# Attention: the first head group's exponentials taken by ScalarE straight from the scores' bank

## The edit

For the first of the four groups VectorE no longer subtracts. Its maxima are written negated, and ScalarE reads the scores from the PSUM bank and takes the exponential with the negated maximum as bias; as a bias is one value a partition and the maximum is one a row and head, this is four calls of 114x114, in place of one of 114x456. The factor 1/4 moves from the exponential to the copy of the queries. Groups 1 to 3 keep their subtraction, and an exponential without the factor.

```diff
-                act.activation(q_sb, A[:, 0:EC * T].rearrange("p (c t) -> p c t", c=EC), ACT.Copy)\
+                act.activation(q_sb, A[:, 0:EC * T].rearrange("p (c t) -> p c t", c=EC), ACT.Copy,
+                               scale=float(DK) ** -0.5)\
                    .then_inc(q_copied, 1)
...
+                def exponentiate_scores():
+                    act.wait_ge(max_done, NG * f + 1)
+                    if not early(f, 1):
+                        act.wait_ge(pT_ps, NG * (f - 1) + 1)
+                    for h in range(HG):
+                        ins = act.activation(probs[:, 0, h, :], bank[2][0:T, h * T:(h + 1) * T], ACT.Exp,
+                                             bias=smax[:, 0, h:h + 1])
+                    ins.then_inc(exp_done, 1)
+
                 def exponentiate(g):
-                    act.wait_ge(shifted, NG * f + g + 1)
-                    act.activation(probs[:, g, :, :], probs[:, g, :, :], ACT.Exp, scale=float(DK) ** -0.5)\
-                       .then_inc(exp_done, 1)
+                    act.wait_ge(shifted, (NG - 1) * f + g)
+                    act.activation(probs[:, g, :, :], probs[:, g, :, :], ACT.Exp).then_inc(exp_done, 1)
...
-                    exponentiate(0)
+                    exponentiate_scores()
...
-                                      AX.X, ALU.max).then_inc(max_done, 1)
+                                      AX.X, ALU.max, negate=(g == 0)).then_inc(max_done, 1)
...
-                    if g == 0 and not early(f, 1):
+                    if g == 1 and not early(f, 1):
                         dve.wait_ge(pT_ps, NG * f)
...
-                    subtract_largest(0)
```

## What the kernel has to compute

```python
attn = jnp.einsum('bhqd,bhkd->bhqk', q, k) * DK ** (-0.5)      # 16 heads, DK = 16
attn = jnp.where(mask, -jnp.inf, attn)
attn = jax.nn.softmax(attn, axis=-1)
out = jnp.einsum('bhqk,bhkd->bhqd', attn, v)
...
h = h + _L0_attn_ref(_layernorm(h, axis=-1), L0_attn_w_attn, L0_attn_w_proj)
h = h + _L0_ffn_ref(_layernorm(h, axis=-1), ...)
```

## Where the time went without the edit

| | before |
|---|---|
| time, median of 3 runs | 374.13 us (373.35 to 374.8) |
| the profiled execution's own time | 374.77 us |
| its span in the trace | 372.6 us |
| TensorE matmul busy | 340.5 us (91%) |
| VectorE busy | 280.1 us (75%) |
| ScalarE busy | 208.1 us (56%) |
| GpSimd busy | 110.6 us (30%) |
| the chain that ended last, TensorE's share | 75% |
| the same, VectorE's share | 7% |
| the same, ScalarE's share | 5% |
| mean granted TensorE clock | 0.979 |

### One profiled run, no edit

The page is one execution under the profiler, slowest core; times in us unless marked ns, Lnnn a source line. Parts: engine busy times, 40 slices in busy tenths (PEclk is TensorE's granted clock), DMA queues, the critical chain, the costliest instruction groups (busy, mean ns, idle before and its releaser), DMA issues.

```text
span 372.6 us, 9667 instructions
## 1 busy us (share of the span) xinstructions
PE 340.5 (91%) x3302; PEld 301.3 (81%) x3302; DVE 280.1 (75%) x570; ACT 208.1 (56%) x502; POOL 110.6 (30%) x192
## 2 busy tenths in 40 slices
PE   4979989999999999999975899999999999999991
PEld 2657677888888888888853799999999999999991
DVE  1866679998998999888997347356877877878860
ACT  1481366777666666666662253354755656656540
POOL 5542522222222222231003302404324325234221
PEclk9999999999999999999996699999999999999998
DMA  7471079910000000000006577847556557463000
GB/s 190 148 244 45 22 229 350 341 57 26 25 23 24 25 25 25 25 25 27 27 28 256 186 289 270 289 142 257 187 162 249 202 183 266 158 235 110 29 2 0
DMA packets 24349, 50.33 MB, mean 135 GB/s; under 512 B 2130, under 2 KB 14587, under 8 KB 24195
## 3 DMA queue, kind: packets, MB, share of 16 engines
q1 hardware_dynamic: 20699, 41.56, 33.4%
q0 software_dynamic: 2816, 7.64, 6.2%
q10 hardware_dynamic: 808, 0.79, 0.7%
HBM read 43.78 MB, written 6.62 MB: 135 GB/s over the span
## 4 chain that ended last, share of the span: by engine, by line
PE 75%; DVE 7%; ACT 5%; DMA 5%; issue 4%; POOL 1%; DVEq 1%; POOLq 0%; ACTq 0%
PE bank L1077 16%; PE bank L1089 11%; PE bank L895 7%; PE bank L967 6%; DMA rows_room<-token_rows,from_row 5%; PE bank L1102 5%; PE bank L990 4%; PE bank L1041 4%; PE bank L834 4%; PE bank L901 3%; PE bank L1048 3%; PE bank L1006 3%; ACT experts L635 3%; PE bank L815 2%; ACT w_ring L726 2%
## 5 line engine op out<-in xcount | busy, mean ns | idle before, releaser
L1077 PE MATMUL bank<-blkT,w_ring 128*128 128x128 f32 x704 | 84.8, 280 | 0.0
L1077 PEld LDWEIGHTS bank<-blkT,w_ring 128*128 128x128 f32 x704 | 83.3, 197 | 0.2
L782 ACT ACTIVATE rows_room<-bank,b1T 128x128 f32<-128x128 f32 x176 | 49.7, 366 | 28.9 <-PE bank L1077 28.9
L772 ACT ACTIVATE w_up<-experts 128x1024 fp32r x34 | 34.1, 1050 | 36.7 <-PE bank L1089 33.4
L732 ACT ACTIVATE w_ring<-w_ring 114x456 f32<-114x456 f32 x64 | 36.3, 582 | 27.7 <-DVE w_ring L1462 27.6
L565 POOL DMA_INDIRECT rows_room<-token_rows,from_row x22 | 22.9, 1042 | 77.8 <-DVE blk_out L1612 71.7
L1455 DVE TENSOR_REDUCE smax<-bank 114x4 f32<-114x456 f32 x64 | 38.7, 626 | 4.1 <-PE bank L990 3.5
L507 POOL TENSOR_TENSOR rs<-mv,eps 114x1 f32<-114x1 f32 (+1 forms) x31 | 5.9, 190 | 115.1 <-DVE mv L1538 96.3
L1599 DVE TENSOR_TENSOR w_low<-experts,w_up 128x1024 fp32r<-128x1024 f32 x34 | 40.0, 1218 | 0.0
L1089 PE MATMUL bank<-w_up,act_up 128*128 128x256 f32 x136 | 39.9, 293 | 0.0
L573 POOL DMA_INDIRECT out_dram<-blk_out,to_row x22 | 28.8, 1311 | 37.1 <-DVE blk_out L1612 31.9
(11 more groups left out here) (179 smaller groups left out, 625.2 us busy)
## 6 DMA issues: line engine op xcount, KB each, us to landing
w_ring<-in_L_ffn_w_dram SPq DMA_DIRECT2D x22, 1024.0 KB, 5.0
experts<-in_L_ffn_w_dram SPq DMA_DIRECT2D x8, 1024.0 KB, 12.0
token_rows<-work SPq DMA_DIRECT2D x16, 228.0 KB
experts<-in_x_dram SPq DMA_DIRECT2D x3, 576.0 KB, 6.8
rows_room<-in_txt_dram SPq DMA_DIRECT2D x1, 1232.0 KB
attn_w<-in_L_ffn_b_dram SPq DMA_DIRECT2D x1, 1024.0 KB, 8.7
experts<-in_L_tok_W_proj_dram ACTq DMA_DIRECT2D x2, 384.0 KB, 5.7
experts<-in_L_attn_w_attn_dram SPq DMA_DIRECT2D x1, 768.0 KB, 4.5
```

Of the source, the lines that this page charges most:

```text
L772: act.activation(w2_up[:, part, :], w2_sb[:, bass.ds(e, 1), part, :], ACT.Copy)\
L782: ins = act.activation(actT[:, par, c, :], bank[2 * par + c // 4][:, c % 4 * 128:(c % 4 + 1) * 128], ACT.Gelu, bias=b1T[:, bass.ds(e * FC ...
L1077: ins = pe.matmul(bank[2 * par + n][:, j * 128:(j + 1) * 128], w1_now[:, slot, c, f * 128:(f + 1) * 128], blkT[:, par, c, :], start=(c == ...
```

## Timing with the edit

Run time stayed within half a per cent, down by 0.36%.

| | before | after |
|---|---|---|
| time, median of 20 runs each | 374.74 us (373.07 to 375.58) | 372.88 us (372.02 to 375.06) |
| ratio after / before | | 0.9964, 95% interval 0.9951 to 0.9977 |
| span of the profiled execution | 372.6 us | 370.3 us |
| VectorE busy | 280.1 us | 272.8 us |
| ScalarE busy | 208.1 us | 216.8 us |

The account below looks back on a forecast made before the run. TensorE was taken to bound the ordinary steps, VectorE's subtraction to stand in the chain in three: 3 x 0.54 = 1.6 us, less a little for TensorE, some 1.4 us, giving 372.7 us, range 371.2 to 374.3.

Parts of the forecast that it names:

- Ordinary steps: Some thirteen steps where the chain of waits runs on TensorE; an earlier group 0 moves nothing, about zero gain.
- The first two steps: TensorE has no second norm or logits there; group 0's subtraction stands in the chain with 0.54 us each, nearly all returned.
- Step 15, with the router's work: The router's work on VectorE sets the pace; removing group 0's subtraction there gives back nearly all of 0.54 us.
- A little is lost where TensorE is the next limit: In the three gaining steps, TensorE as next limit takes a little of 1.6 us, leaving some 1.4 us.
- A call of 114 columns: Group 0's exponential on ScalarE: 0.25 us a call, four in 1.0 to 1.2 us in place of 0.58, in idle time.
- The way to slower: At 0.55 us a call ScalarE's queue slips; group 3's transposes wait 0.25 us in 14 steps; slower by over 0.5%: 0.06.

## Afterwards

### Why the prediction was right, and where a term was mis-sized

The prediction was 372.7 us, 1.4 less; measured were 372.88 us and a ratio of 0.9964 (0.9951 to 0.9977), 1.35 us less. The main cause: in three of the sixteen steps that make scores (the first two and step 15) group 0's subtraction, 0.54 us each, stood in VectorE's part of the chain that sets the end, and it is gone. With the new path in those three steps alone and the old one in the other thirteen, the kernel took 374.17 us against 375.01, a ratio of 0.9971 (0.9950 to 0.9992), and its steps had the lengths of the whole change. These lengths repeat from kernel to kernel: the first two steps took 6.96 or 6.97 and 9.01 us in the four kernels with the new path there, and 7.50 and 9.53 or 9.54 in the four without it.

The place of the gain was foreseen; that its size was hit to 0.05 us is in part luck. The interval is 0.86 to 1.84 us, the two medians differ by 1.86, and 372.7 was reckoned from 374.13 us, the median of three runs of a kernel whose median over twenty is 374.74.

- *Ordinary steps give nothing, because TensorE sets their pace and group 0's softmax is early.* Held. The stretch of steps 2 to 14 took 124.15 us before and 124.14 after, with 5.45 us less work on VectorE. With the new path in these steps alone the ratio was 0.9996 (0.9977 to 1.0016). The first exponentials end 0.86 us earlier within the step; ScalarE then waits for TensorE's queries and transposes. Its wait for TensorE before the copies of the transposes rose from 3.2 to 11.0 us over the stretch.
- *The first two steps give back 0.54 us each.* Held: 0.53 and 0.52. In the second of them the whole chain now lies on TensorE, so that a further cut on VectorE would bring nothing there.
- *Step 15, with the router's work, gives 0.54 us.* Held in the trace: 13.30 to 12.76 us, and 12.76 in all four kernels with the new path there. With the change in this step alone the ratio was 1.0002 (0.9984 to 1.0020), which can't resolve so little. With four more such subtractions put into the step of the kernel before, the time rose by 1.8 us (1.2 to 2.5) for 2.16 us added, so the step's chain does reach the end. Whether all of the 0.54 us gets there is not shown: step 15 and the stretch behind it together took 26.14 to 27.70 us in the four traces with the new path there, and 27.45 to 28.03 in the three without it and without added work.
- *A little is lost where TensorE is the next limit.* This was allowed for as 0.2 us of the 1.6, and the place was wrong: within the three steps nothing was lost, 1.59 of 1.62 us came. What varies is the stretch behind step 15, below, and neither its 0.21 us in this pair of traces nor the rest of the difference to the measured 1.35 us can be put down to the change.
- *A call of 114 columns takes 0.25 us on ScalarE, and four take 1.0 to 1.2.* The first number was mis-sized: the calls last 357 ns in the middle. The second held, in part by luck: it was four times the wrong 0.25 us, while calls of 357 ns overlap, and four in a row took 1.10 us, a new one about every 0.25 us. The trace's row of that line (its count, and ns shortest/middle/longest):

```profile
L736 ACT ACTIVATE w_ring<-bank,smax x64: 347/357/384, 46.5 to 189.7; 114x114 f32<-114x114 f32 x64
```

The Trainium skill, "ScalarE: Activation LUTs", section "What ACT_TABLE_LOAD costs", gives a call whose bias is an operand in memory about 280 ns and 0.833 ns a column, and lets calls in a row overlap by about 93 ns. By that page the estimate is 375 ns for 114 columns and 1.22 us for four; the trace agrees on the call within 5%, and has the four 10% shorter.

- *The way to slower: 0.55 us a call, until group 3's transposes wait, 377.5 us.* It didn't come, as the calls came every 0.25 us. (Its own terms, 0.25 us in each of 14 steps on 374.13 us, make 377.6.)

One thing limits how well such a change can be timed. Between the tags of step 15 and their second transposition the traces of the eight kernels run took 13.38 to 14.94 us, in no order that fits the change: before 14.73, after 14.94, with the new path in steps 2 to 14 only 14.73, in step 15 only 14.75, in steps 0 and 1 only 14.16, in steps 0, 1 and 15 only 13.38 with the extra counter and 14.25 without it, with four subtractions more 14.33. TensorE's mean granted clock in this stretch was 0.56 after, 0.66 before and 0.72 in the shortest, of levels that are 2.4 GHz and half of that. TensorE's work in step 15 has gaps (it was busy for 7.53 of 13.30 us before and for 7.52 of 12.76 after), the clock dropped to 1.2 GHz late in that step, at about 196 us before and 197 after, and when it came back differed: before at about 203 us, with a second drop from 206.5 to 213, and after not until about 211. The longest stretch has the lowest clock and the shortest the highest, while those between do not fall in line, so the clock explains the ends and not every difference. The Trainium skill, "TensorE: Matmul & The Clock Gate", section "What's actually happening", says of the start of a kernel that the number of matmuls at the lower clock differs from run to run; that fits what these traces show at a later place.

### What to carry to other kernels

Before a change is costed, ask in which of the repeated steps its engine is in the chain of waits: here the first two steps, where TensorE has less to do, and step 15, where VectorE has more, gave all of the gain, and the thirteen between gave none. An engine can have time to spare in the steady state and be the limit at the edges, and its share of busy time, 75% here, tells of neither. An experiment that splits a change by step must keep the bookkeeping in the loop as it was: a counter of its own for one group cost 0.71 us in one such kernel, as much as half of the effect looked for, and 0.20 us in another.

### What the runs showed of the hardware that was not expected

- With group 0's subtractions counted on a semaphore of their own, the number of waits being the same, the eight looped steps took between 9.56 and 9.86 us in place of 9.53 to 9.59, and steps 2 to 14 together 0.71 us more (0.70 in a second such kernel). The first looped step took 0.33 us of it, and there VectorE's copy of the logits came after 0.49 us of idle time. With the same counter and another target (`f + 1` for `f - 1`) the steps took 9.55 to 9.59 us and the stretch 0.20 us more. What makes the difference was not isolated.
- ScalarE's calls with a bias lasted 357 ns for 114 columns, but the four, which do not depend on each other, followed each other about every 0.25 us, so that they cost 1.10 us against 0.58 us for one call of all columns.
- The start of the attention, ahead of which the kernels differ only in the factor on the first copy of the queries, came between 44.69 and 46.24 us in the eight traces; a pair of spans alone (372.6 and 370.3 us) would have overstated the gain, as 0.63 us of that difference lay ahead of the first step.
